# Attention layers: scores of the first two units ahead of v, v's bias within the output's, another order of reciprocals and copies, head groups summed ahead

### Which function is being tuned?

```python
def _L1_attn_ref(x, w_in, b_in, w_out, b_out):      # H = 16, dh = 8, L = 256
    qkv = x @ w_in + b_in
    q, k, v = (heads(t) for t in jnp.split(qkv, 3, axis=-1))
    scores = jnp.einsum('bhqd,bhkd->bhqk', q, k) / math.sqrt(dh)
    scores = scores + alibi_bias(H, L)[None]        # causal
    attn = jax.nn.softmax(scores, axis=-1)
    out = jnp.einsum('bhqk,bhkd->bhqd', attn, v)
    return out.transpose(0, 2, 1, 3).reshape(B, L, D) @ w_out + b_out

# layer 3, twice: rotary q and k, windows of 64 keys that look one window back
    sim = jnp.where(mask, -big, jnp.einsum('bhwid,bhwjd->bhwij', bq, bk))
    out = jnp.einsum('bhwij,bhwjd->bhwid', jax.nn.softmax(sim, axis=-1), bv)
    x = x + out.reshape(b, n, INNER) @ wo           # no biases
```

### What was edited?

In the ALiBi layer v is made after the scores of unit 1 instead of unit 0, without its bias. The bias of v, multiplied with the output weights, is added once to the output's bias. In all three layers VectorE inverts unit u-1 after the maxima of unit u, and ScalarE takes its copy before the exponentials of its unit. At the end, the head groups that are complete are summed for a whole sequence in one go (`begin_out`), and the last four units add only the last group.

```diff
@@ -1775,6 +1775,7 @@
                 "normsq", "squared", "rawed", "logged", "rooted", "sined", "clipped", "cosed", "summed"))
         else:
             bias_scaled, tabled = marks("bias_scaled", [0]), marks("tabled", N)
+            v_bias_out, o_bias_made = sem(f"{name}_v_bias_out"), sem(f"{name}_o_bias_made")
         shifted = sem(f"{name}_shifted")
         if not rotary:
 
@@ -1805,7 +1806,7 @@
 
         def v_tiles(u):
 
-            return (range(2 * u, 2 * u + 2) if rotary else range(NT if u == 0 else 0)) if u < 2 else ()
+            return (range(2 * u, 2 * u + 2) if rotary else range(NT * u)) if u < 2 else ()
 
         def copied(t):
 
@@ -1876,10 +1877,7 @@
                 if rotary:
                     last = sined if t % 2 else clipped
                     pe.wait_ge(last.sem, last.at(6 + t // 2))
-                mm = nc.tensor.matmul(at, tokens, v_w[:], start=True, stop=rotary)
-                if not rotary:
-                    mm = nc.tensor.matmul(at, C.ones[:, 0:P], v_b[:], start=False, stop=True)
-                mm.then_inc(v_made.sem, v_made.step(t))
+                nc.tensor.matmul(at, tokens, v_w[:], start=True, stop=True).then_inc(v_made.sem, v_made.step(t))
 
             def score(u):
                 g, b, qt = units[u]
@@ -1946,9 +1944,19 @@
                 g, b, qt = units[u]
                 pe.wait_ge(o_copied.sem, o_copied.at(u))
                 at = slice((b * QT + qt) * P, (b * QT + qt + 1) * P)
-                for f in range(FC):
-                    mm = nc.tensor.matmul(bank[:, SCORE[0] + b, at], o_w[:, f, :], o_t[:, f, at], start=f == 0, stop=f == FC - 1)
+                for f in range(FC - OC, FC):
+                    mm = nc.tensor.matmul(bank[:, SCORE[0] + b, at], o_w[:, f, :], o_t[:, f, at], start=False,
+                                          stop=qt == QT - 1 and f == FC - 1)
                 mm.then_inc(out_made.sem, out_made.step(u))
+
+            def begin_out():
+
+                pe.wait_ge(expd.sem, expd.at(NU - QT))
+                pe.wait_ge(o_copied.sem, o_copied.at(NU - VALUE_LAG - 1))
+                for b in range(BATCH):
+                    at = slice(b * SEQ, (b + 1) * SEQ)
+                    for f in range(FC - OC):
+                        nc.tensor.matmul(bank[:, SCORE[0] + b, at], o_w[:, f, :], o_t[:, f, at], start=f == 0, stop=False)
 
             if rotary:
                 pe.wait_ge(shifted, 3)
@@ -1957,8 +1965,13 @@
                 for g in range(NG):
                     norm.variance(pe, g)
                 C.wait_weights(pe, "L1_attn")
+                for f in range(FC):
+                    mm = nc.tensor.matmul(bank[:, 3, 0:1], o_w[:, f, :], v_b[:, f:f + 1], start=f == 0, stop=f == FC - 1)
+                mm.then_inc(v_bias_out, 1)
                 pe.wait_ge(src_normed.sem, src_normed.at(NG - 1))
             for n in BEFORE:
+                if not rotary and n == 3:
+                    pe.wait_ge(o_bias_made, 1)
                 project(n)
                 if rotary and n:
                     sum_squares(n - 1)
@@ -1979,8 +1992,7 @@
                     turn(u - TURN_LAG)
                 value(u - VALUE_LAG)
                 if u == NU:
-
-                    pe.wait_ge(expd.sem, expd.at(NU - 1))
+                    begin_out()
                 else:
                     project_out(u - VALUE_LAG - 1)
             project_out(NU - 1)
@@ -2067,12 +2079,12 @@
                 for n in N:
                     table(n)
             for u in U:
+                if u >= TURN_LAG:
+                    for t in turns_of(u - TURN_LAG):
+                        copy(t)
                 exps(u)
                 for t in v_tiles(u):
                     copy_v(t)
-                if u >= TURN_LAG:
-                    for t in turns_of(u - TURN_LAG):
-                        copy(t)
             for u in range(NU - TURN_LAG, NU):
                 for t in turns_of(u):
                     copy(t)
@@ -2147,23 +2159,28 @@
                 nc.vector.tensor_scalar(qk_b[:, 0], qk_b[:, 0], scale, None, ALU.mult).then_inc(bias_scaled.sem, bias_scaled.step(0))
                 for g in range(NG):
                     norm.scale(dve, g, src[:, g * G:(g + 1) * G]).then_inc(src_normed.sem, src_normed.step(g))
+                dve.wait_ge(v_bias_out, 1)
+                nc.vector.tensor_tensor(o_b[:], o_b[:], bank[:, 3, 0:1], ALU.add).then_inc(o_bias_made, 1)
                 for n in BEFORE:
                     add_bias(n)
             for u in U:
                 if not rotary or u >= 2:
                     maxima(u)
+                if u:
+                    invert(u - 1)
                 if len(BEFORE) + u in N:
                     add_bias(len(BEFORE) + u)
                 if u >= TURN_LAG:
                     for t in turns_of(u - TURN_LAG):
                         copy(t)
-                invert(u)
                 if u >= VALUE_LAG:
                     copy_o(u - VALUE_LAG)
             for u in range(NU, NU + VALUE_LAG):
                 if u - TURN_LAG < NU:
                     for t in turns_of(u - TURN_LAG):
                         copy(t)
+                if u == NU:
+                    invert(NU - 1)
                 copy_o(u - VALUE_LAG)
             for b in range(BATCH):
                 dve.wait_ge(out_made.sem, out_made.at(units.index((GROUPS - 1, b, QT - 1))))
@@ -2211,7 +2228,9 @@
     w["a1_qkw"] = np.stack([spread(win[:, :128]), spread(win[:, 128:256])], 1)
     w["a1_qkb"] = np.stack([spread(bin_[:, :128])[0].T, spread(bin_[:, 128:256])[0].T], 1)
     w["a1_vw"] = win[:, 256:]
-    w["a1_vb"] = bin_[:, 256:]
+    w["a1_vb"] = np.zeros((4, 32, 4), np.float32)
+    w["a1_vb"][:, :8] = bin_[0, 256:].reshape(4, 4, 8).transpose(1, 2, 0)
+    w["a1_vb"] = w["a1_vb"].reshape(P, 4)
     w["a1_ow"] = np.zeros((4, 32, 4, P), np.float32)
     w["a1_ow"][:, :8] = q("w_out").reshape(4, 4, 8, P).transpose(1, 2, 0, 3)
     w["a1_ow"] = w["a1_ow"].reshape(P, 4, P)
```

### Where does the old version spend its time?

One profiled execution on the slowest core, in us unless ns is written; L12 is line 12 of the kernel. 1 busy time (PEld: TensorE's weight loads), 2 busy tenths in 40 slices (PEclk: granted clock), 3 DMA queues, 4 the chain that ended last, 5 costly groups with the idle time before them and its releaser, 6 DMA issues. The chain is left out here.

```text
span 746.8 us, 8666 instructions; the slowest of 8 cores (738.5 to 746.8 us)
## 1 busy us (share of the span) xinstructions
PE 556.3 (74%) x2641; PEld 379.5 (51%) x2641; DVE 533.2 (71%) x841; ACT 395.2 (53%) x1005; POOL 369.2 (49%) x217
## 2 busy tenths in 40 slices
PE   4018006799857688996599898998997698879886
PEld 2017004456645335784277676676675444664474
DVE  4898963346564794666599999999999367537653
ACT  4540003446514633423687797797795267538733
POOL 0567000134402280005398998998999467308620
PEclk9559556768775678998599999999999989999999
DMA  3987000000000600000625734724833000000000
GB/s 89 289 245 253 3 1 0 1 0 3 1 1 15 176 23 1 1 0 1 201 57 170 189 59 179 210 51 165 213 73 142 0 0 1 2 1 0 1 2 14
DMA packets 24396, 52.88 MB, mean 71 GB/s; under 512 B 8704, under 2 KB 11550, under 8 KB 23838
## 3 DMA queue, kind: packets, MB, share of 16 engines
q1 hardware_dynamic: 23342, 52.16, 24.3%
q10 hardware_dynamic: 1008, 0.17, 0.1%
HBM read 51.68 MB, written 0.56 MB: 70 GB/s over the span
## 5 line engine op out<-in xcount | busy, mean ns | idle before, releaser
L1264 POOL TENSOR_TENSOR m_hs<-m_hs,m_c_ring 128x1024 f32<-128x1024 f32 x64 | 149.7, 2363 | 14.6 <-DVE m_hs L1127 14.3
L1127 DVE TENSOR_TENSOR_SCAN m_hs<-m_bank,m_inp 128x1024 f32<-128x1024 f32 x64 | 144.5, 2281 | 2.3 <-ACT m_bank L1055 1.7
L930 PE MATMUL m_bank<-m_hs,w_c_ident 128*128 128x256 f32 x512 | 123.5, 391 | 1.9 <-POOL m_hs L1264 1.9
L1055 ACT ACTIVATE m_bank<-m_delta,m_decay 128x255 f32<-128x255 f32 x256 | 106.2, 462 | 24.1 <-DVE m_hs L1127 23.6
L930 PEld LDWEIGHTS m_bank<-m_hs,w_c_ident 128*128 128x128 f32 x512 | 96.7, 194 | 24.3 <-POOL m_hs L1264 7.5
L1256 POOL TENSOR_TENSOR m_inp<-m_b_ring,m_du 128x1024 f32<-128x1024 f32 x24 | 56.6, 2358 | 16.2 <-DMA m_b_ring<-m_rows 16.0
L1841 POOL TENSOR_TENSOR a_prob<-a_prob,a_rden 128x512 f32<-128x512 f32 (+1 forms) x16 | 23.5, 1466 | 42.0 <-DVE a_rden L2117 42.0
L2466 PE MATMUL p_gbank<-p_prod,w_c_ident 128*128 128x128 f32 x112 | 14.6, 292 | 38.9 <-POOL p_prod L2435 38.9
L2046 ACT ACTIVATE a_prob<-a_bank,a_nmax 128x128 f32<-128x128 f32 (+1 forms) x64 | 26.1, 419 | 26.1 <-DVE a_nmax L2113 26.1
L1142 DVE TENSOR_TENSOR m_inp<-m_b_ring,m_bank 128x1024 f32<-128x1024 f32 x32 | 38.7, 1208 | 0.7 <-issue 0.7
L2676 ACT ACTIVATE p_ht<-p_tps 32x512 f32<-32x512 f32 x1 | 0.6, 587 | 67.5 <-PE p_tps L2682 67.5
(11 more groups left out here) (431 smaller groups left out, 1401.8 us busy)
## 6 DMA issues: line engine op xcount, KB each, us to landing
m_c_ring<-m_rows SPq DMA_DIRECT2D x36, 512.0 KB, 10.5
m_b_ring<-m_rows SPq DMA_DIRECT2D x27, 512.0 KB, 10.1
w_m_tap_rows<-in_m_tap_rows SPq DMA_DIRECT2D x4, 512.0 KB
m_b_ring<-m_rows SPq DMA_DIRECT2D x8, 256.0 KB, 6.5
w_m_in_w<-in_m_in_w SPq DMA_DIRECT2D x5, 256.0 KB
w_c_pos<-in_c_pos SPq DMA_DIRECT2D x1, 1024.0 KB
w_moe_gate<-in_moe_gate SPq DMA_DIRECT2D x1, 1024.0 KB
w_moe_up<-in_moe_up SPq DMA_DIRECT2D x1, 1024.0 KB
```

What stands on the lines that cost most here:

```text
L930: ins = mm(y_ps[u % 2][:, h], C.ident[:], hs[:, q % 2, h, s, :], start=False, stop=j == STEPS[-1] and s == 3)
L1055: ins = activation(dA[h][:, s, 1:], delta[:, u % 2, h, 1:], ACT.Exp, scale=decay[:, l, h, n:n + 1])
L1127: v.tensor_tensor_scan(flat(hs[:, q % 2, h]), flat(dA[h]), flat(inp[:, q % 2, h]), 0.0, ALU.mult, ALU.add)\
L1264: nc.gpsimd.tensor_tensor(hs[:, q % 2, h], hs[:, q % 2, h], c_ring[:, q], ALU.mult)\
```

### What were the times without the change?

| | before |
|---|---|
| median of 3 runs | 755.34 us (745.55, 755.34, 756.15) |
| profiled execution | 748.68 us, span of its slowest core (core 3) 746.8 us |
| spans of the cores | 738.5 to 746.8 us |
| mean granted TensorE clock of the cores | 0.848 to 0.906 |
| PE / DVE / ACT / POOL busy in the span | 74% / 71% / 53% / 49% |
| ScalarE's wait for maxima, exponentials of `a` (64 instructions) | 26.1 us |
| the same, exponentials of `l` (64 instructions, both layers) | 12.9 us |
| GpSimd's wait for the reciprocals, `a` / `l` | 42.0 us / 23.6 us |

### Did it help?

The edit saved 2.6% of the run time.

The changed kernel took 747.13 us in the median of its executions (725.68 to 764.42), the kernel before, run beside it, 755.75 us (745.48 to 793.92). Both medians contain executions in which one die ran at a lower clock; the ratio leaves those out: 0.9736, with a 95% interval of 0.9694 to 0.9778, or some 20 us of 745.5.

What follows compares the result with a forecast made beforehand. The loop between the softmax engines and, close behind it, TensorE was taken to set the attention layers' pace. The terms 5 + 2 + 2 + 3 + 1.5 = 13.5 us off 755.3 gave 742 us, range 732 to 751.

Steps and rivals of the forecast that it cites:

- the main mechanism: Attention layers' softmax loop: with the reciprocal behind the next maxima, the maxima run under the exponentials; 5 plus 2 us.
- the pairs: Loop over pairs of units: seven ALiBi pairs at about 0.5 to 1 us, say 5 us; two rotary layers 2 us.
- the start: ALiBi layer's start: v's four bias products go and, with scores ahead of v, the first reciprocal comes earlier; 2 us.
- the ends: Layers' ends: output products move ahead into TensorE's wait for the last probabilities; 1.5 us in each of three layers.
- the loop's size: Gain in the softmax loop, limited by TensorE's idle 0.51 us per pair: ALiBi layer 5 us, two rotary layers 2 us.
- The rival: In each pair, exponentials behind ScalarE's copy wait for transposes, or busier TensorE gets low clock longer; slower, 762 us.

### Why was the prediction right, and where its sum was wrong?

The prediction was 742 us, 13.5 us less than before, most likely a gain just under 2%. The direction and the main mechanism were right, and the median of 747.13 us lies in the range of 732 to 751. That it lies there is partly luck: the ratio is a gain of 2.6%, about 20 us, half as much again as the sum, and the two shortest times of the changed kernel, 725.68 and 726.03 us, lie below the range. A gain over 2% was also held less likely (0.42) than a change within 2% (0.54). The prediction named the right cause and sized its three terms badly: the pairs and the start too small, the ends too large.

**The main cause** is the reciprocal's place. The old order put VectorE's reciprocal of unit u, which waits for the exponentials of u, ahead of the maxima of u+1, for which the next exponentials wait, so ScalarE and VectorE took turns. The Trainium skill, in "TensorE: Matmul & The Clock Gate", section "Architectural detail: the array is 16× 32×32, not 1× 128×128", calls ScalarE's and VectorE's queues strictly first in, first out; the trace agrees, since VectorE stood still 1.41 us before every second reciprocal, with the next maxima behind it. With that order alone changed, the kernel before became 1.96% faster (0.9774 to 0.9834 of its time), 14.6 us of the 20; with it alone undone, the changed kernel was only 0.6% faster than before (0.9914 to 0.9960 of its time), where it had been 2.6%. In that last kernel the ALiBi layer took 8.4 us more and each rotary layer 2.5 us more than in the changed kernel, on cores that kept full clock in both.

**The term that was furthest off: the loop's size.** The prediction gave 5 us to the ALiBi layer's pairs and 2 us to the rotary layers. It took as the limit TensorE's idle 0.51 us in a pair on a core granted 0.81 of the clock, guessed 1 us for full clock, and went between the two. The idle time was right at both clocks: on a full-clock core of the kernel before TensorE stood idle for 0.81 + 0.22 us in a pair. The gain was a little more than the idle time in both cases. Two cores that were granted 0.81, in the changed kernel with v back ahead of unit 1's scores, needed 5.43 us for a pair of the new order, 0.59 less than 6.02. At full clock a pair falls to 4.74 us, 1.28 less, and in the profiled execution of the changed kernel all eight cores had full clock through these pairs. So going halfway was the error, as the runs went at full clock here. Between the first transposes and the last exponentials of the ALiBi layer it made 6.5 us on the core of before that had full clock through most of that stretch, and 7.1 to 8.1 us on those with less; and 2.2 us in each of the two rotary layers, where the prediction gave 1. The same order also shortened the ends, by 1.0 us in each layer, which the prediction put down to something else.

**The start.** The prediction gave 2 us to v without its bias and behind the next scores. From the first exponentials to the first transposes it took 12.4 to 16.3 us before and 8.5 after. At full clock three parts make this up: 2.4 us are the bias products, 0.7 us the place of v, and 0.8 us came with the new orders (12.4 us before, 11.6 with both orders changed and v as before, one core each). The bias products were under-sized: v with its bias took 3.2 us, without it 0.9, because half the passes go and each pass beside a bias product had taken 0.2 us and not 0.11. The rest, 1.7 to 3.9 us on the other cores of before and 2.6 us with the reciprocal's order alone, goes with a stretch at half clock while TensorE was busy with v and its bias, which is not there in the changed kernel. Why it stays away is open. It is not v and its bias alone: in the changed kernel with the reciprocal back in its old place half clock was granted later in the layer on three of eight cores (0.50 from 158 to 164 us on one), and with ScalarE's copy put back as well on all eight.

**The ends: the mechanism failed.** The prediction gave 4.5 us to the output products moved ahead, "where TensorE waits for the last probabilities". A gap exists in the kernel before, 1.05 us ahead of the last transposes but one in a rotary layer, ended by a copy of VectorE, and with the reciprocals late the products moved ahead saved 0.5 us of a rotary layer's end (9.6 against 10.1 us) and 0.3 of the ALiBi layer's, a third of what was forecast or less. The early reciprocals close the gap, so the products summed ahead delay the last transposes by about what they save. With the old output projection put back in the changed kernel a rotary layer's end took 9.1 us instead of 9.3, the ALiBi layer's 8.4 instead of 8.3, and the time could not be told apart.

**The rival** was that ScalarE's copy ahead of the exponentials would make them wait for transposes, and that a busier TensorE would be granted less clock: 762 us. Neither showed. In the kernel before, both orders together took 732.63 us and the reciprocal's order alone 732.53 us; the mean granted clock of the cores was 0.848 to 0.906 before and 0.874 to 0.903 after.

What is left open: how much of the 20 us belongs to the clock that happened to be granted in this layer. On cores at full clock the parts above are worth 8.4 and 5 us for the reciprocal and 3.1 us for v and its bias; what is over, an estimated 3 us, is of the size of the half-clock stretches. In a kernel of nearly the same work (v back ahead of unit 1's scores) two cores had 0.81 through the layer, needed 6.4 us more than the others from its first exponentials to its last addition, and ended at 732 to 733 us instead of 721 to 724.

### What carries over to other kernels?

In a loop of two in-order engines look for an instruction that waits for the slow step and stands ahead of one that feeds the next round; if its result is needed late (here for transposes that TensorE makes three units later), move it behind the feeding one. Size the gain by the idle time that the next engine has in a round, read at full clock and at the reduced clock, and give both: a pair fell by 1.28 us where TensorE had been idle for 1.03, and by 0.59 where it had been idle for 0.51. And do not count two savings on the same idle gap, as work moved ahead into a wait saves nothing once another part of the change has closed the wait.

### What did the runs show of the hardware?

- A one-row bias product accumulated behind each product of v (1 x 128 and 128 x 128 weights in turn) cost more than its share: 16 passes in 3.2 us, 0.2 us each, against 8 passes in 0.9 us, 0.11 us each, from start to the start of the next work, both at full clock. Which part of the alternation costs it was not tried.
- A granted clock of 0.81 was held on cores 2 and 3 through the pairs of the ALiBi layer in two kernels' profiles: before (0.81 from 176 to 182 us on core 2, 1.00 from 180 to 186 us on core 1 of the same die) and in the changed kernel with v back ahead of unit 1's scores (pairs of 5.43 us on these two cores, of 4.74 us on the six others). The Trainium skill, in "TensorE: Matmul & The Clock Gate", section "Seeing it yourself", has a current limit that takes the whole die to 13/16, which is 0.81; the figure agrees with the trace, the whole die does not, as in the second case the other two cores of that die stayed at full clock.
